# Grouped attention in a two-layer hybrid model: value products one tile later, the copy of a head's result ahead of the exponential, the query projection in two halves

## The diff under test

Value products come at lag 9 instead of 8, and with them the copy (12 for 11) and the output products (14 for 13). On ScalarE the copy is called ahead of the exponent of the same step. A query projection is done in two steps of three matmuls: its first half at the end of a unit's last step, its second half in the step after it (in step 0 both halves of unit 2). With it the rotation moves: two of its instructions in steps with n % 4 == 1 and the third in the next one; the addition on GpSimd comes one step earlier.

```diff
-    LAG, PV, SAVED, OUT = 3, 8, 11, 13
+    LAG, PV, SAVED, OUT = 3, 9, 12, 14
...
             def added(n):
                 m = n // TPB + 1
-                if n % TPB == 1 and 2 <= m < UNITS:
+                if n % TPB == 0 and 2 <= m < UNITS:
                     add(m)
...
             def rotation(n):
 
-                m, i = n // TPB, n % TPB
-                if i >= 2:
-                    m, part = m + 2, i - 2
-                else:
-                    m, part = m + 1, i + 2
-                if 2 <= m < UNITS:
-                    rotate(m, part)
+                m, i = n // TPB + 2, n % TPB
+                if m < UNITS:
+                    for part in ((), (0, 1), (2,), ())[i]:
+                        rotate(m, part)
...
-            steps((LAG, save), (0, exponent), (SAVED, save_output))
+            steps((LAG, save), (SAVED, save_output), (0, exponent))
...
-            def project(m):
-                if m:
+            def project(m, c):
+                if m and c == 0:
                     pe.wait_ge(q_turned, m)
                 b, h = m // HEADS, m % HEADS
-                for c in range(DC):
-                    cols = slice(h * P, (h + 1) * P)
-                    last = mm3(nc, ps[:, QB, :], (mem.wq_hi[:, c, cols], mem.wq_lo[:, c, cols]), core.xt(c, b * SEQ, SEQ),
-                               start=c == 0, stop=c == DC - 1)
-                last.then_inc(q_done, 1)
+                cols = slice(h * P, (h + 1) * P)
+                last = mm3(nc, ps[:, QB, :], (mem.wq_hi[:, c, cols], mem.wq_lo[:, c, cols]), core.xt(c, b * SEQ, SEQ),
+                           start=c == 0, stop=c == DC - 1)
+                if c == DC - 1:
+                    last.then_inc(q_done, 1)
 
             def projection(n):
-                m = n // TPB + 2
-                if n % TPB == 1 and m < UNITS:
-                    project(m)
+                m, i = n // TPB + 2, n % TPB
+                if i == TPB - 1 and m + 1 < UNITS:
+                    project(m + 1, 0)
+                if i == 0 and m < UNITS:
+                    for c in range(0 if n == 0 else 1, DC):
+                        project(m, c)
...
             for m in range(2):
-                project(m)
+                for c in range(DC):
+                    project(m, c)
```

## What the kernel has to compute

```python
B, S, D = 2, 512, 256            # as applied here
H, KV, HD = (16, 4, 128)
def attention(x, wq, wk, wv, wo):
    q = (x @ wq).reshape(b, s, H, HD)
    k = (x @ wk).reshape(b, s, KV, HD)
    v = (x @ wv).reshape(b, s, KV, HD)
    q = apply_rope(q, cos, sin)
    k = apply_rope(k, cos, sin)
    k, v = jnp.repeat(k, H // KV, axis=2), jnp.repeat(v, H // KV, axis=2)
    scores = jnp.einsum('bqhd,bkhd->bhqk', q, k) / np.sqrt(HD)
    scores = jnp.where(causal[None, None], scores, jnp.finfo(scores.dtype).min)
    probs = jax.nn.softmax(scores, axis=-1)
    out = jnp.einsum('bhqk,bkhd->bqhd', probs, v).reshape(b, s, H * HD)
    return out @ wo
...
attn_out = attention(rmsnorm(hidden_states, norm1_w), wq, wk, wv, wo)
h = hidden_states + attn_out
out = h + moe(rmsnorm(h, norm2_w), gate_w, w1, w3, w2)
```

## The kernel as it stood

| | |
|---|---|
| time, median of 3 runs | 2456.43 us (2454.56 to 2456.98) |
| profiled execution | 2450.68 us, span of its trace 2448.9 us |
| granted TensorE clock, mean over the span | 0.909 of full speed |
| busy share of the span | PE 81%, PEld 67%, DVE 58%, ACT 47%, POOL 30% |
| grouped attention, first time | 119.5 to 430 us of the span: 310.5 us, of them PE busy 283.9 |
| grouped attention, second time | 881.6 to 1194 us: 312.4 us, of them PE busy 284.4 |
| line 954, the copy of a head's result | 64 times, 587 ns each |

### Its profile

How to read it: one execution, slowest core, us unless ns; L and a number is a source line. 1 busy time by engine, 2 the same in 40 slices (tenths; PEclk the granted TensorE clock), 3 DMA queues, 4 the chain that set the end, 5 groups by cost and what they waited for, 6 DMA issues and landing times. The chain is left out here.

```text
span 2448.9 us, 40406 instructions
## 1 busy us (share of the span) xinstructions
PE 1979.1 (81%) x12109; PEld 1636.2 (67%) x12109; DVE 1424.4 (58%) x4016; ACT 1160.3 (47%) x3316; POOL 736.3 (30%) x947
## 2 busy tenths in 40 slices
PE   2689999598488689999689499999988658888976
PEld 1567777497367657777489488788876347777763
DVE  6766665422478566666612465566664447777873
ACT  1244444221278334444322377777773136766751
POOL 0344443132055054444133000000013114554531
PEclk6799999799599699999889799999999779999998
DMA  0200000596111200000199200000000111111101
GB/s 25 95 1 1 1 1 1 196 331 235 37 36 27 95 1 1 1 1 1 61 321 328 78 14 14 13 13 13 21 2 25 43 37 38 33 36 36 34 1 41
DMA packets 103196, 140.15 MB, mean 57 GB/s; under 512 B 14022, under 2 KB 65772, under 8 KB 102508
## 3 DMA queue, kind: packets, MB, share of 16 engines
q1 hardware_dynamic: 96428, 123.90, 16.2%
q0 software_dynamic: 4416, 12.06, 1.3%
q10 hardware_dynamic: 2176, 2.10, 0.3%
HBM read 108.93 MB, written 11.27 MB: 49 GB/s over the span
## 5 line engine op out<-in xcount | busy, mean ns | idle before, releaser
L1869 POOL TENSOR_TENSOR prob<-prob,share 128x256 f32<-128x256 f32 (+3 forms) x384 | 254.5, 668 | 284.6 <-DVE share L2004 279.7
L845 POOL TENSOR_TENSOR prob<-prob,share 128x128 f32<-128x128 f32 (+3 forms) x256 | 184.7, 721 | 326.1 <-DVE share L902 325.6
L943 ACT ACTIVATE pt_hi<-ps 128x128 fp32r<-128x128 f32 (+3 forms) x256 | 112.1, 438 | 289.1 <-PE ps L994 289.1
L895 DVE TENSOR_REDUCE shift<-ps 128x1 f32<-128x128 f32 (+3 forms) x256 | 124.8, 488 | 178.8 <-PE ps L986 178.7
L1916 ACT ACTIVATE prob<-ps,shift 128x256 f32<-128x256 f32 (+3 forms) x384 | 192.0, 500 | 47.1 <-DVE shift L1997 40.7
L2012 DVE TENSOR_TENSOR pt_lo<-ps,pt_hi 128x256 fp32r<-128x256 f32 (+3 forms) x384 | 173.7, 453 | 65.1 <-ACT pt_hi L1927 55.5
L1927 ACT ACTIVATE pt_hi<-ps 128x256 fp32r<-128x256 f32 (+3 forms) x384 | 157.9, 411 | 98.4 <-PE ps L2091 95.6
L2091 PE MATMUL ps<-ident,prob 128*128 128x128 f32 x864 | 164.9, 283 | 40.5 <-DVE pt_lo L2012 31.1
L1997 DVE TENSOR_REDUCE shift<-ps 128x1 f32<-128x256 f32 (+3 forms) x384 | 172.0, 448 | 35.1 <-PE ps L2081 32.8
L984 PE MATMUL ps<-kt,qt 128*128 128x128 f32 (+3 forms) x512 | 184.8, 444 | 5.1 <-POOL qt L852 3.3
L1535 PE MATMUL ps<-xt,up 128*128 128x128 f32 x1472 | 176.6, 279 | 0.0
(11 more groups left out here) (451 smaller groups left out, 5494.8 us busy)
## 6 DMA issues: line engine op xcount, KB each, us to landing
up<-in_L_ffn_w SPq DMA_DIRECT2D x92, 512.0 KB, 6.4
dn<-in_L_ffn_w SPq DMA_DIRECT2D x46, 512.0 KB, 5.1
queries_in<-u SPq DMA_DIRECT2D x96, 128.0 KB, 2.3
keys_in<-u SPq DMA_DIRECT2D x80, 64.0 KB, 2.0
wq<-in_L_ffn_wq SPq DMA_DIRECT2D x2, 2048.0 KB
wo<-in_L_ffn_wo SPq DMA_DIRECT2D x2, 2048.0 KB, 15.7
given<-rows SPq DMA_DIRECT2D x4, 1024.0 KB
back<-made SPq DMA_DIRECT2D x8, 256.0 KB, 4.7
```

Source lines behind the costliest of these rows:

```text
L845: nc.gpsimd.tensor_tensor(prob[:, d, 0:keys(n)], prob[:, d, 0:keys(n)], share[:, d, :].to_broadcast([P, keys(n)]), ALU.mult).then_inc(p_no ...
L1869: nc.gpsimd.tensor_tensor(prob[:, d, 0:keys], prob[:, d, 0:keys], share[:, d, :].to_broadcast([P, keys]), ALU.mult).then_inc(p_normed, 1)
```

## Forecast, written ahead of the run

TensorE was taken to set the period, waiting 60 times for the copy of a head's result. Removing the waits gives -55.9 us, the heads +1.8, so -54.1 from 2456.43: 2402.3 us, range 2394 to 2420.

## Measured

The edit saved 2.3% of the run time.

| | before | after |
|---|---|---|
| time, median (lowest to highest) | 2456.55 us (2454.56 to 2456.98) | 2400.01 us (2397.49 to 2402.6) |
| ratio of the times, 95% interval | 1 | 0.9771, 0.9755 to 0.9788 |
| profiled execution, span | 2450.68, 2448.9 | 2402.48, 2400.7 |
| grouped attention, first and second stage | 312.7 and 312.7 us | 286.8 and 286.7 us |
| period of a unit in the steady part (distance between the starts of two units' first value products) | 9.45 us | 8.53 us |

The kernel is 2.3% faster: 56.5 us by the medians, where 54.1 were forecast. The two stages of the profiled pair give 25.9 + 26.0 = 51.9 us.

A forecast was written before the change was run, and what follows sets the result against it.

The forecast's parts named there:

- the step sum 8.56: TensorE's new unit laid out piece by piece: four steps of 1.67, 1.89, 2.11 and 2.89 us.
- the other way: TensorE's new unit time taken as the old period less the cost of one wait: 9.45 - 0.92 = 8.53 us.
- What a wait costs: TensorE's wait for the copy costs 0.92 us a unit by matmul starts, 55.9 us for 60 waits.
- only the idle: Rival: only the 42.1 us of idle shown on TensorE comes back, giving 2416.1 us; chance 0.08.
- The copy: Copy ends at 1.7, TensorE may go on at 1.84, next first value product at 2.85; 1.0 us over.
- no change: Rival: products, copy and outputs all move one tile, so the wait moves with them; 2456 us, chance 0.07.
- The exponent behind the copy: On ScalarE, step 0's exponent ends by 2.4; step 2's score needs its bank at 3.56; 1.1 us over, no cost.
- The rotation: Third part finishes 0.4 us before the projection's first half needs it; rival that the projection waits: 2431 us, chance 0.10.
- The closed loop of the slower rival: Rotation, projection, products, copy, exponent and score loop: 5.8 us a unit, 3.6 to spare; if 10.0, 2489 us; chance 0.05.
- The ends of the stage: Pipeline filling at each stage's head gets 0.9 us worse, 1.8 in all, at the upper clock.
- the pieces of the prediction: TensorE durations read from matmul starts: half a projection 0.73 us, one output product 0.44.
- its bound: Upper bound for the head: its 11 us of matmuls all at 1.2 GHz cost 7 us a stage, 14 in all.

The follow-up runs named there:

- order_alone: Kernel before with only the copy called ahead of the exponent of the same step on ScalarE, lags and projection as before; 2408.68 us, ratio 0.9821.
- halves_alone: Kernel before with only the projection in two halves and the rotation and addition moved with it, old lags and ScalarE order; 2403.32 us, ratio 0.9789.
- lag_alone: Kernel before with only the lags of value products, copy and output products raised by one; 2410.75 us, ratio 0.9814.
- whole_projection: Changed kernel with projection, rotation and addition put back as before, leaving later lags and the copy ahead of the exponent; 2410.8 us, ratio 0.9809.
- changed_again: The changed kernel unaltered, measured once more as the mark for head_again and two_banks_in_the_head on the same chip; 2403.61 us, ratio 0.9791.
- head_again: head_as_before measured once more, beside the changed kernel; 2400.42 us, ratio 0.9772.
- head_as_before: Changed kernel with the projection of unit 2 alone put back from step 0 to step 1, behind the second score; 2397.67 us, ratio 0.9759.
- two_banks_in_the_head: head_as_before with unit 1's projection in the value products' empty bank, so it need not wait for unit 0's rotation; 2394.7 us, ratio 0.975.
- lag_early_rotation: Kernel before with lags raised by one and the rotation's instructions moved earlier, projection whole; 2406.43 us, ratio 0.9798.

## Review

### Why the prediction was right or wrong

**What bounds the kernel.** TensorE's own work did: with the wait gone the period is that work, and the step sum 8.56 (8.53 by the other way) met 8.53.

**What a wait costs.** The prediction took 0.92 us from the distances between starts against the 0.69 of the idle column. The period fell by 9.45 - 8.53 = 0.92, just that. The 42.1 us of idle in the earlier trace rows gave back 51.9 in the two stages of the profiled pair, the longer head already deducted, so the rival "only the idle" fell. The Trainium skill, "Perfetto Trace Analysis", section "Identifying the Most-Contended Engine", distrusts the busy share of matmuls, because pipelined ones look smaller in a trace. The distrust agrees with these rows, the direction does not: here they look larger, 8.78 us busy in the earlier trace rows for work that takes 8.53, which hid 0.23 of each wait.

**The copy.** Forecast: 2.85 us from the last value product's issue to the next first one, copy done with 1.0 us over. Measured: 316.01 - 313.15 = 2.86, and the copy at 314.89, plus 0.14 to reach TensorE, leaves 0.98. The rival "no change" said that the wait would move with the products; it did not, with still one bank for all value products. The prediction put the wait of before down to the order of ScalarE's queue and to no lack of work. The order is one cure, as order_alone shows; but halves_alone has the old order and loses the wait in most units by work alone, so what decides is whether the copy's chain is longer than the cover.

**The exponent behind the copy.** Forecast 1.1 over. It ends at 315.14 and the score that needs its bank starts at 316.89 in the same timeline: 1.75, partly because the exponent of 128 keys takes 0.37 where the working allowed 0.69.

**The rotation**, called the tightest place with 0.4 us to spare: its third part ends at 310.70 and the projection's first half starts at 311.41. With 0.1 to reach TensorE, 0.6 was left. That the danger was real is seen in lag_alone and whole_projection, where the same hand-over costs 0.13 us a unit. The closed loop of the slower rival never closed: no wait of its kind stands in the steady part.

**The ends of the stage: the step that missed.** The prediction made the head 0.9 us a stage worse, 1.8 in all, by adding up waits at the upper clock ("nearest to the rows at the upper level, as the clock is 1.00 in the 30 us from 890 on"). Of the 55.9 us that the waits were worth by its sum the stages gained 51.9, so their ends took back 4.0 in all, 2.0 a stage. Idle time is not the reason. Without the entry into the stage, which both have, TensorE's waits in the first 30 us of the first stage were 5.5 us before (3.0 for rotations, 1.6 for additions, 0.9 for exponents) and 5.8 after:
```profile
PE ps L36 <- DVE crossed L695: 5.6, 4, 2.2
PE ps L36 <- PEq L88: 2.8, 1, 2.8
PE ps L984 <- ACT prob L931: 0.2, 1, 0.2
```
The waits for additions went, as forecast; a fourth wait for a rotation came, and the two halves wait 0.95 and 0.85 where 1.1 each was forecast:
```profile
130.46 0.80 PE L36 MATMUL ps<-xt_hi,wq_hi 128*128 128x512 f32 x1 [1.65 <-DVE crossed L695]
...
137.71 0.50 PE L36 MATMUL ps<-xt_hi,wq_hi 128*128 128x512 f32 x1 [0.95 <-DVE crossed L695]
...
144.08 0.50 PE L36 MATMUL ps<-xt_hi,wq_hi 128*128 128x512 f32 x1 [0.85 <-DVE crossed L695]
```
What differs is the granted clock of those 30 us. Windows from the start of each stage, of before:
```profile
119.57:149.57 30.00, 23.93 (x104) 16.22 (x104) 19.50 (x48) 12.07 (x36) 12.59 (x15) 0.89 0.00 1
881.67:911.67 30.00, 23.11 (x104) 15.87 (x104) 19.60 (x48) 12.17 (x36) 12.59 (x15) 0.89 0.00 1
```
Before did 104 matmuls there at 0.89; after did 93 and 94 at 0.77, with about as much busy time. At the steady pace of 49 matmuls in 8.53 us the 11 and 10 missing ones are roughly 1.9 and 1.7 us. That the clock goes with the loss, and not the new order by itself, is seen in halves_alone. Its projections stand in the new order too, and its first stage had the clock of before, its second that of after:
```profile
120.77:150.77 30.00, 24.43 (x108) 16.83 (x109) 20.25 (x47) 10.98 (x33) 11.81 (x14) 0.89 0.00 1
861.10:891.10 30.00, 24.07 (x97) 16.74 (x98) 18.22 (x43) 10.09 (x30) 11.21 (x14) 0.77 0.00 1
```
The score of tile 20 (the first of unit 5), in the first stage of before and of after and in both of halves_alone, is a mark behind the head:
```profile
166.89 0.39 PE L984 MATMUL ps<-kt,qt 128*128 128x128 f32 x2
```
```profile
168.29 0.44 PE L984 MATMUL ps<-kt,qt 128*128 128x128 f32 x2
```
```profile
167.60 0.38 PE L984 MATMUL ps<-kt,qt 128*128 128x128 f32 x2
...
909.97 0.38 PE L984 MATMUL ps<-kt,qt 128*128 128x128 f32 x2
```
From the start of the stage that is 47.3 us in before, 47.7 in after, and 46.8 and 48.9 in halves_alone. An estimate takes off the waits for the copy up to there (two in before, some 2.0; one in halves_alone, 0.8; none in after) and, from the pieces of the prediction, the work that a kernel has done beyond before by then (half a projection in halves_alone, 0.7; the same less one output product in after, 0.3). That leaves 45.3 for before at 0.89, 45.3 for halves_alone at 0.89, 47.4 for halves_alone at 0.77 and 47.4 for after at 0.77. So against before the new order cost nothing that this shows at 0.89, where the prediction forecast 0.9 a stage at the upper clock, and some 2 us a stage went with the lower clock.

The same windows of changed_again and of head_again, which differ in the head alone:
```profile
120.18:150.18 30.00, 23.99 (x102) 16.27 (x102) 20.20 (x47) 10.95 (x33) 11.78 (x14) 0.86 0.00 1
855.60:885.60 30.00, 24.09 (x93) 16.18 (x93) 18.73 (x43) 10.59 (x31) 11.70 (x14) 0.77 0.00 1
```
```profile
120.48:150.48 30.00, 24.83 (x109) 17.35 (x110) 20.75 (x49) 11.61 (x35) 12.57 (x15) 0.85 0.00 1
858.33:888.33 30.00, 25.12 (x115) 17.56 (x116) 21.27 (x50) 12.74 (x38) 13.55 (x16) 0.89 0.00 1
```
With the new head the stage is 286.8, 286.7 and 286.9 us at 0.77, and 285.4 at 0.86. With the old head it is 284.5 at 0.85 (here, and in head_as_before), and 283.3 at 0.89; head_as_before has 285.6 in its second stage:
```profile
855.80:885.80 30.00, 25.67 (x99) 17.27 (x100) 20.04 (x45) 10.80 (x32) 11.77 (x14) 0.77 0.00 1
```
So within the changed kernel the new head costs 286.8 - 285.6 = 1.2 us a stage against the old one at 0.77 and 285.4 - 284.5 = 0.9 at about 0.85. That is not the prediction's 0.9, which stands against before; the other parts of the change seem to gain about as much at the head. Between 0.86 and 0.77 the same head differs by 1.5 us (the two stages of changed_again). The prediction had order and clock both in hand, but set the clock's part to nothing at its middle value and to 7 us a stage at its bound. The window on which it leaned, from 890 on, begins behind the part of the head that matters.

Why one stage is granted 0.77 and another of the same kernel 0.86 was not settled. Of the stages in the table and of before and after, 5 of the 8 with the new head and 5 of the 16 with the old one (two_banks_in_the_head aside) had 0.77; that is too few to tell whether the order makes the lower clock likelier. The Trainium skill, "TensorE: Matmul & The Clock Gate", section "What's actually happening", holds that the number of slow matmuls at a start varies from run to run of one kernel; the rows here show such a spread at the head of a stage in the middle of a program. The step that failed is thus this term of the sum: 1.8 us, all of it for the order, where 4.0 were measured, most or all of it with the clock. It lay inside the range, and a spread between executions of as much as that hides it in the total.

By the profiles the sum is 55.9 less 4.0, 51.9 in the stages, against 54.1 forecast. By the medians it is 56.5 in the first measurement and 51.4 (2455.0 - 2403.61) in the last. The forecast of the whole lies between them, and that the first came so near to it is in part luck.

### What to carry to other kernels

Here a wait for the copy that empties a bank between two groups of matmuls could be removed in three independent ways: other matmul work between the groups, the second group later, or the copy further forward in its engine's queue. Try each alone before combining them, since all three bought the same 0.8 to 0.92 us a unit, and look for the next wait underneath (here the rotation, 0.13 us) by the period rather than by the idle column. At the head of a pipeline, read the granted clock of those first microseconds in more than one execution before pricing a reorder there.

### What the runs showed that was not expected

- A wait of 0.12 us on TensorE left no idle in the trace: the projection in lag_alone starts 0.37 us after the transposes, in lag_early_rotation 0.25, and both rows are without idle; only the distance of the starts and the period (8.66 against 8.52) show it.
- Two stages of the same program in the same execution can be granted different clocks in their first 30 us: 0.86 and 0.77 in changed_again, 0.85 and 0.89 in head_again. Their stages differ by 1.5 and 1.1 us.
- A second bank for a single projection in the head goes with as much as the order of the head did: two_banks_in_the_head has stages of 283.1 + 281.6 = 564.7 us, 3.1 below head_again, at a higher granted clock. The Trainium skill, "Perfetto Trace Analysis", section "Matmuls" (under "Optimizing Tensor Performance"), wants independent groups in different banks; here, with nothing else to put between the first two projections, the 2.19 us in front of the second agree, whereas for the value products the wait went with the bank unchanged.
